# Ranks and one-hot rows moved into attention, and padding products on TensorE behind it

## The chip, the cores and the metric

The kernel runs on one core of a Trainium2 chip. The metric is the device time of one execution in microseconds (us). The engines are TensorE (PE, matrix products), VectorE (DVE), ScalarE (ACT), GpSimd (POOL) and SyncE (SP, which here issues DMAs).

## What is computed

One pre-norm transformer layer on x of 4 x 1024 tokens of width 128, all in float32. Both halves add to the residual:

```python
x = x + attn(layernorm(x))      # 16 heads of 8, a window of 7 keys around each token
x = x + moe(layernorm(x))       # 8 experts of width 512, each token goes to its best 2

def moe(x):                     # x: T x 128
    probs = softmax(x @ gate_w + gate_b)
    top_w, top_idx = top_k(probs, 2)
    top_w = top_w / sum(top_w)
    h = silu(x @ w1[e]) * (x @ w3[e])      # for each expert e
    out_e = h @ w2[e]
    return sum over the 2 chosen e of top_w * out_e
```

The attention weights of a head are also multiplied by 7 positional factors, which a small network computes from cw1 to cb3 ("connection" below).

## The kernel before

**Attention** works on 8 chunks of 512 tokens in a software pipeline. Each engine runs a list of stages per iteration i, in an order written out by hand for three phases: FILL (i = -9 to -1), STEADY (0 to 5) and DRAIN (6 to 11). `on(stage, i + k)` runs a stage for chunk i + k if there is one. The engines meet at semaphores only. For chunk c the stages are: `ln1` (statistics on DVE, their scaling on POOL, the normalised rows on ACT), `turn` and `project` (transposes and three projections on PE, `xnT_out` and `qkv_out` on ACT), `qk` (products of queries with shifted keys, four of seven on DVE, three on POOL), `score` on PE, `scoresT_out`, `turn_scores`, `softmax_a`, `exp`, `weigh` (POOL), `softmax_b`, `turn_fw`, `fwT_out`; `spread_pair` on PE with `pvs` on DVE and `add` on POOL, four times; `out_unit` five times on PE into ps_att; `residual` (DVE), `ln2` (three engines), `turn2`, `x2nT_out`, `choose` (logits), `gate` (best two and their indices), `gap_out`, `weights` and `weight_2`. SP then stores the rows with their two weights to DRAM (`token_rows`), for a later gather. The small network runs as `connect_1` to `connect_6` during FILL. `choices` turns the indices into 0/1 marks per expert, for four chunks at a time (`chosen`, `either`).

Beside it the expert weights come in: SP loads w1 and w3 of an expert into one of four buffers (`load_w`), ACT rounds them to w_hi (`w_hi_out`), POOL subtracts to get w_lo (`split_w`), and a buffer is loaded again once its w_lo is made.

**The middle stage** sorts the 8192 (token, choice) pairs by expert into 71 tiles of 128 places. When all chunks are through, PE counts with two products (L1184), DVE scans the counts and finds the place of each pair in small steps (L922 to L942). Then for each of 64 groups of 128 pairs two one-hot matrices are made: `part_hot` (128 x 128, which row of a tile; shared out to ACT, POOL and DVE by `PART_BY`) and `tile_hot` (128 x 71, which tile; DVE, L950), the second also times the row number (L954). 64 products of the two (L1195) give a table: for each place the tile and the row that its token comes from. DVE turns it into addresses (L958 to L967), and sets `table_read`.

**The expert tiles.** For each of the 71 tiles POOL gathers 128 rows (L501), PE transposes them (L1207), multiplies three times each with w1 and w3 in split precision (L1222 to L1224), ACT and DVE make silu times product, PE transposes (L1231) and multiplies with w2 (L1240), ACT scales (L686), POOL scatters to `parts` (L508). At the end `parts` is loaded, added to x and stored.

**Memory.** `attn_mem` holds keys, values, queries and the score products in attention, then the one-hot matrices and the table's steps, and at the end `parts`. w_hi and w_lo have memory of their own.

## Time and profile before

| | us |
|---|---|
| median of 3 runs (lowest, highest) | 437.33 (435.84, 437.61) |
| the profiled execution | 436.32 |
| its span, first to last instruction | 434.4 |
| PE busy in it | 362.3 (83%) |
| DVE busy | 259.9 (60%) |
| ACT busy | 207.1 (48%) |
| POOL busy | 275.1 (63%) |
| mean granted TensorE clock | 0.915 of 2.4 GHz |

Times below are from the profiled execution and count from its first instruction. Attention lasts until 160.4 us, the middle stage until the first tile at 203.3, the expert tiles until 410.7. An engine's busy time doesn't say what bounds a stage; the waits between the engines do. PE's products are pipelined, so the duration of a group holds the latency of its last one. The granted clock is 1.00 at 2.4 GHz and 0.50 at 1.2 GHz.

### The profile page before, as it was taken

The page shows a single profiled execution, that of the slowest core. Times are in us where ns is not written, and L with a number is a line of the kernel's source. Part 1 is how long each engine was busy: PE and PEld are TensorE (multiplying, and loading weights), DVE is VectorE, ACT ScalarE, POOL GpSimd, SP SyncE. Part 2 cuts the span into 40 slices and gives each one's busy share as a digit, 9 for nine tenths or more (in the row PEclk, how much of TensorE's full clock was granted, in tenths as well). Part 3 has the DMA queues.
Part 4 walks back from the last instruction along what each step waited for, and adds up shares of the span by engine and source line. Part 5 has one row for each costly group of instructions (what it writes and reads, how often), then busy time and mean ns, then how long its engine had stood idle before and what let it go on. Part 6 is the DMA issues. An engine that isn't in the chain of part 4 may idle for free.

```text
span 434.4 us, 7823 instructions
## 1 busy us (share of the span) xinstructions
PE 362.3 (83%) x2210; PEld 272.0 (63%) x2210; DVE 259.9 (60%) x770; ACT 207.1 (48%) x440; POOL 275.1 (63%) x321
## 2 busy tenths in 40 slices
PE   5687999999988893154999999999999999999700
PEld 2232546645646672042888888888888888888600
DVE  3588787787887653994545445445445454444155
ACT  2763454464326434580555555555555555455400
POOL 3698789787684561595366676666766766666400
PEclk9889999999999985565999999999999999999955
DMA  5506301110221111001011111111111111111089
GB/s 160 163 1 175 124 26 48 26 46 28 73 74 31 45 49 28 22 0 32 25 45 50 44 50 49 45 50 46 49 49 44 51 50 37 50 44 50 25 268 317
DMA packets 26966, 28.15 MB, mean 65 GB/s; under 512 B 3680, under 2 KB 21472, under 8 KB 26928
## 3 DMA queue, kind: packets, MB, share of 16 engines
q1 hardware_dynamic: 21536, 17.48, 13.7%
q0 software_dynamic: 4544, 9.39, 7.8%
q10 hardware_dynamic: 848, 0.80, 0.7%
q8 instruction: 21, 0.34, 0.3%
q14 instruction: 17, 0.14, 0.1%
HBM read 18.71 MB, written 8.95 MB: 64 GB/s over the span
## 4 chain that ended last, share of the span: by engine, by line
PE 67%; DVE 9%; POOL 7%; DMA 6%; issue 4%; ACT 3%; SPq 2%; ACTq 0%; POOLq 0%; DVEq 0%
PE ps_att L1240 13%; PE ps_fw L1231 7%; PE ps_att L1117 7%; PE ps_pair L1102 6%; PE ps_proj L1044 4%; PE ps_proj L1222 4%; PE ps_pair L1222 4%; PE ps_proj L1223 4%; PE ps_pair L1224 4%; PE ps_pair L1223 4%; PE ps_proj L1224 4%; PE ps_score L1056 3%; DVE attn_mem L950 3%; DMA xn_mem<-token_rows,slot_meta 2%; DMA attn_mem<-parts 2%
## 5 line engine op out<-in xcount | busy, mean ns | idle before, releaser
L508 POOL DMA_INDIRECT parts<-values,slot_meta x71 | 70.0, 986 | 51.6 <-ACT values L686 50.7
L501 POOL DMA_INDIRECT xn_mem<-token_rows,slot_meta x71 | 69.3, 975 | 27.1 <-issue 21.0
L1001 DVE TENSOR_TENSOR soft_b<-soft_a,ps_pair 128x512 f32<-128x512 f32 x71 | 48.8, 687 | 53.4 <-ACT soft_a L673 48.4
L1240 PE MATMUL ps_att<-w_sb,hidT 128*128 x568 | 75.2, 275 | 0.6 <-ACT values L686 0.5
L1240 PEld LDWEIGHTS ps_att<-w_sb,hidT 128*128 128x128 f32 x568 | 69.0, 192 | 0.9 <-issue 0.9
L673 ACT ACTIVATE soft_a<-ps_proj 128x512 f32<-128x512 f32 x71 | 42.5, 598 | 45.2 <-PE ps_proj L1224 45.2
L679 ACT COPY hidT<-ps_fw 128x512 f32<-128x512 f32 x71 | 41.6, 586 | 38.1 <-PE ps_fw L1231 37.9
L981 DVE CAST x_hi<-ps_tr 128x128 fp32r<-128x128 f32 x71 | 20.7, 291 | 51.1 <-PE ps_tr L1207 51.1
L1117 PEld LDWEIGHTS ps_att<-wo_sb,values 128*128 128x128 f32 x320 | 39.9, 199 | 9.9 <-POOL values L428 5.0
L1117 PE MATMUL ps_att<-wo_sb,values 128*128 128x128 f32 x320 | 43.0, 286 | 3.0 <-POOL values L428 3.0
L842 DVE TENSOR_TENSOR values<-ps_pair,attn_mem 128x1024 f32<-128x1024 f32 (+1 forms) x32 | 34.9, 1090 | 13.4 <-PE ps_pair L1102 8.9
L1231 PE MATMUL ps_fw<-ident,soft_b 128*128 128x128 f32 x284 | 42.5, 272 | 0.0
L1231 PEld LDWEIGHTS ps_fw<-ident,soft_b 128*128 128x128 f32 x284 | 35.4, 140 | 9.7
L1102 PE MATMUL ps_pair<-fwT,spread 32*128 32x512 f32 x112 | 36.0, 640 | 2.1 <-DVE values L842 2.1
L686 ACT ACTIVATE values<-ps_att,coef 128x128 f32<-128x128 f32 x71 | 26.1, 368 | 23.1 <-PE ps_att L1240 23.1
L1222 PE MATMUL ps_proj<-w_hi,x_hi 128*128 x71 | 34.6, 488 | 0.0
L422 POOL TENSOR_TENSOR attn_mem<-attn_mem 128x512 f32<-128x512 f32 x24 | 29.3, 1239 | 2.3 <-PE ps_score L1056 1.4
L1044 PE MATMUL ps_proj<-xnT,wqkv 128*128 128x512 f32 x48 | 26.6, 681 | 4.6 <-ACT attn_mem L571 3.0
L438 POOL TENSOR_TENSOR w_lo<-w_raw_mem,w_hi 128x512 fp32r<-128x512 f32 x16 | 20.6, 1288 | 13.9 <-ACT w_hi L612 13.9
L1222 PE MATMUL ps_pair<-w_hi,x_hi 128*128 x71 | 28.5, 401 | 0.0
L1223 PE MATMUL ps_proj<-w_lo,x_hi 128*128 x71 | 28.4, 400 | 0.0
L1223 PE MATMUL ps_pair<-w_lo,x_hi 128*128 x71 | 28.3, 399 | 0.0
(142 smaller groups left out, 643.7 us busy)
## 6 DMA issues: line engine op xcount, KB each, us to landing
w_raw_mem<-in_w SPq DMA_DIRECT2D x16, 256.0 KB, 3.0
attn_mem<-parts SPq DMA_DIRECT2D x8, 512.0 KB, 7.4
token_rows<-x2n SPq DMA_DIRECT2D x8, 260.0 KB, 3.2
x_tok<-in_x SPq DMA_DIRECT2D x8, 256.0 KB, 3.4
out_y<-x_tok SPq DMA_DIRECT2D x8, 256.0 KB, 5.4
xn_mem<-token_rows,slot_meta POOLq DMA_INDIRECT x71, 2.5
parts<-values,slot_meta POOLq DMA_INDIRECT x71, 2.3
w_raw_mem<-in_conn ACTq DMA_DIRECT2D x1, 504.9 KB, 4.0
```

Of the source, the lines that this page charges most:

```text
L501: nc.gpsimd.indirect_dma_start(out=xg[r], out_offset=None, in_=token_rows[:, :], in_offset=bass.IndirectOffsetOnAxis(ap=slot_meta[:, s, 0: ...
L508: nc.gpsimd.indirect_dma_start(out=parts[:, :], out_offset=bass.IndirectOffsetOnAxis(ap=slot_meta[:, s, 2:3].bitcast(U32), axis=0), in_=y[ ...
L673: nc.scalar.activation(sil[:, r % 2, :], ps_gate[r % 2][:], ACT.Silu).then_inc(silu_done, 1)
L679: nc.scalar.copy(hidT[:, r % 2, :], ps_hid[:]).then_inc(hidT_ready, 1)
L1001: nc.vector.tensor_tensor(hid[:, r % 2, :], sil[:, r % 2, :], ps_up[r % 2], ALU.mult).then_inc(hid_ready, 1)
L1044: nc.tensor.matmul(ps_proj[n % 2][:], wqkv[:, j, :], xnT[:], start=True, stop=True).then_inc(projected, 1)
L1102: last = nc.tensor.matmul(ps_pair[:, k, :], spread[rows, odd, :], fwT[rows, :], start=True, stop=True, tile_position=(at * 2 * H, 0))
L1117: last = nc.tensor.matmul(ps_att[:, t * D:(t + 1) * D], pv[:, UNITS[u], t * P:(t + 1) * P], wo_sb[:], start=(u == 0 and t == 0), stop=(u = ...
L1222: nc.tensor.matmul(dst[r % 2], x_hi[:, r % 2, :], hi, start=True, stop=False)
L1223: nc.tensor.matmul(dst[r % 2], x_hi[:, r % 2, :], lo, start=False, stop=False)
L1231: last = nc.tensor.transpose(ps_hid[:, j * P:(j + 1) * P], hid[:, r % 2, j * P:(j + 1) * P], ident[:])
L1240: last = nc.tensor.matmul(ps_y[:, 0:D], hidT[:, r % 2, j * P:(j + 1) * P], w2_sb[:, bass.ds(e, 1), j, :].rearrange("p a d -> p (a d)"), st ...
```

## The change

- **Ranks per chunk.** `choices` runs for each chunk. A new PE stage `rank` counts, for each pair of the chunk, how many pairs before it chose the same expert, with a running total (`carry`), into a corner of ps_pair; the last chunk's also gives the totals. A new DVE stage `places` turns the ranks into a tile offset and a row. `spread_pair` waits until the ranks three chunks back have been read.
- **part_hot per chunk, on ACT.** `gaps` (eight Abs), `mark_hots` (two Relu) and `tile_hots` (four Relu) make the one-hot row matrices of a chunk in two scalings: one times the own row number, with 128 more for the second choice, and one times the token tile's number. They have memory of their own.
- **After attention** DVE needs only the first tile of each expert: five steps on eight numbers, one product with `chosen`, one sum, and then `tile_hot`, eight wide comparisons. The table is now 128 products of 71 columns, two for each group (before 64 of 142). Reading it takes fewer steps. An unused place now gathers row 0, the one row of zeros.
- **Padding products** (`keep_clock`): 16 before the last `turn2`, 3 before the last `choose`, 9 before the last `rank`, 18 before the table and 14 behind it. Each is 128 x 128 by 512 columns into ps_proj and nobody reads the result.
- **w_lo in attn_mem.** It takes the place of keys, queries and score products. SP therefore waits for all score products and loads w1 and w3 a second time, in four DMAs of 1 MB, between the row store of chunk 2 and `load_w(12)`; POOL subtracts in place (`split_lo`), 16 times in iterations 7 to 11. The four load buffers are free again once w_hi is made.
- **Order.** The lists of all four engines in all three phases are written anew. On PE `connect` moves from i = -3 to i = -5, ahead of `project(0)`; on DVE pair 0 of `qk` is done an iteration earlier; in DRAIN ACT does `w_hi_out` and half of `gaps` ahead of `exp` and `x2nT_out`.

```diff
+            def keep_clock(n):
+                pe.wait_ge(qkv_ready, 3 * NC)
+                pe.wait_ge(w_hi_ready, 1)
+                for _ in range(n):
+                    nc.tensor.matmul(ps_proj[0][:], w_hi[:, 0, 0, 0:P], w_hi[:, 0, 0, :], start=True, stop=True)
...
+            def rank(c):
+                if c == NC - 1:
+                    keep_clock(9)
+                pe.wait_ge(choices_made, c + 1)
...
+                pe.wait_ge(pv_ready, min(len(PAIRS) * (c + LAG) + 3, len(PAIRS) * NC))
+                upper, every = (count_w16[:, j, :] for j in range(2))
+                if c == NC - 1:
...
+                    nc.tensor.matmul(ps_count[:, 0:E], every, carry[:], start=True, stop=False)
+                    for t in range(NT):
+                        last = nc.tensor.matmul(ps_count[:, 0:E], every, either[:, t, :], start=False, stop=(t == NT - 1))
+                    last.then_inc(counted, 1)
...
+            def places(c):
+                dve.wait_ge(ranks_done, c + 1)
...
+                nc.vector.tensor_copy(place[:, c], place_i[:, 1:3]).then_inc(places_ready, 1)
...
+                if c == 2:
+                    sp.wait_ge(scored, 2 * NC)
+                    for q in range(4):
+                        es = slice(q % 2 * (E // 2), (q % 2 + 1) * (E // 2))
+                        sp.dma_start(w_lo_raw[:, q // 2, es, :], (w1, w3)[q // 2][es].rearrange("e p f -> p e f")).then_inc(lo_loaded[q], 16)
...
             for i in DRAIN:
+                on(ln1, i + 6)
                 on(xnT_out, i + 5)
                 on(scoresT_out, i + 2)
+                on(w_hi_out, i)
+                on(gaps, i - 4, 0)
+                on(exp, i + 1)
+                on(x2nT_out, i - 2)
+                on(gaps, i - 4, 1)
+                on(mark_hots, i - 4)
+                on(qkv_out, i + 4)
+                on(tile_hots, i - 4)
                 on(gap_out, i - 2)
+                on(fwT_out, i + 1)
                 on(ln2, i - 1)
...
+            keep_clock(18)
+            for c in range(NC):
+                pe.wait_ge(part_hot_ready, c + 1)
+                pe.wait_ge(hots_ready, c + 1)
+                for n in range(K * NT):
+                    for j in range(2):
+                        last = nc.tensor.matmul(ps_count[:, j * SLOTS:(j + 1) * SLOTS], part_hot[:, c, j, n, :], tile_hot[:, c, n, :],
+                                                start=(c == 0 and n == 0 and j == 0), stop=(c == NC - 1 and n == K * NT - 1), skip_group_check=True)
             last.then_inc(table_done, 1)
+            keep_clock(14)
```

## Rows read from the trace of the kernel before

**Rows 1.** Busy time by stretch: from:to us, length, busy us (instructions), granted clock, DMA.

```profile
38.37:100.71 62.34, 62.34 (x351) 33.84 (x351) 48.01 (x105) 29.31 (x61) 52.01 (x57) 1.00 0.26 76
101.48:116.35 14.87, 13.57 (x90) 8.24 (x90) 12.86 (x35) 5.85 (x16) 11.29 (x13) 1.00 0.21 54
...
156.00:157.00 1.00, 1.00 (x6) 1.00 (x6) 0.71 (x2) 0.77 (x2) 1.00 (x2) 0.50 0.00 0
...
160.38:203.33 42.95, 13.34 (x92) 10.31 (x90) 31.55 (x154) 20.22 (x53) 21.20 (x34) 0.57 0.06 16
203.33:410.73 207.40, 205.37 (x1348) 180.90 (x1348) 98.30 (x281) 109.83 (x213) 134.47 (x138) 0.99 0.17 45
410.73:434.40 23.67, 0.00 (x0) 0.00 (x0) 11.07 (x16) 0.36 (x1) 0.97 (x1) 0.53 0.87 271
```

**Rows 2.** The chain that ended last, attention to first tile: start us, us, what.

```profile
167.82 1.89 PE ps_fw L1090 x8
...
172.72 0.62 PE ps_score L1184 x2
...
178.98 1.44 DVE attn_mem L950 x8
...
195.29 1.14 PE ps_score L1195 x8
...
198.63 1.52 POOL xn_mem L501
...
203.33 0.48 PE ps_tr L1207
203.81 0.43 PE ps_proj L1222
...
208.84 0.23 PE ps_proj L1222
```

**Rows 3.** PE in order of time: start us, us, instruction, [idle before it, releaser].

```profile
108.97 1.16 PE L1117 MATMUL ps_att<-wo_sb,values 128*128 128x128 f32 x8 [1.30 <-POOL values L428]
...
116.06 2.84 PE L1117 MATMUL ps_att<-wo_sb,values 128*128 128x128 f32 x24
...
126.44 1.06 PE L1056 MATMUL ps_score<-attn_mem,heads 128*32 128x512 f32 x6
...
146.69 1.13 PE L1102 MATMUL ps_pair<-fwT,spread 32*128 32x512 f32 x4
...
155.77 4.57 PE L1117 MATMUL ps_att<-wo_sb,values 128*128 128x128 f32 x24
...
186.26 3.00 PE L1195 MATMUL ps_score<-attn_mem 128*128 128x142 bf16 x24 [2.46 <-ACT attn_mem L667]
...
191.74 0.68 PE L1195 MATMUL ps_score<-attn_mem 128*128 128x142 bf16 x8 [1.12 <-DVE attn_mem L954]
```

**Rows 4.** ScalarE (ACT) in order of time, same columns.

```profile
137.34 0.58 ACT L583 ACTIVATE soft_a<-soft_a 128x448 f32<-128x448 f32 x1 [1.48 <-DVE soft_a L787]
...
179.02 2.44 ACT L663 ACTIVATE values<-iota,slot_part 128x128 bf16<-128x128 bf16 x8 [7.56 <-DVEq L942]
181.49 1.06 ACT L667 ACTIVATE attn_mem<-values 128x1024 bf16<-128x1024 bf16 x1
```

**Rows 5.** VectorE (DVE) in order of time, same columns.

```profile
14.92 1.18 DVE L721 COPY c_rep<-c_out 112x128 f32<-112x128 f32 x1
...
177.03 1.01 DVE L936 TENSOR_REDUCE slot<-soft_b 128x64 f32<-128x512 f32 x1
178.07 0.19 DVE L937 CAST slot_i<-slot 128x64 int32<-128x64 f32 x1
...
198.32 0.73 DVE L969 TENSOR_TENSOR attn_mem<-need_upto,iota 1x568 f32<-1x568 f32 x1
```

**Rows 6.** GpSimd (POOL) in order of time, same columns.

```profile
14.74 1.28 POOL L408 TENSOR_TENSOR x_tok<-x_tok,bo_sb 128x512 f32<-128x512 f32 x1 [2.29 <-DMA reset<-in_reset]
...
153.00 1.29 POOL L438 TENSOR_TENSOR w_lo<-w_raw_mem,w_hi 128x512 fp32r<-128x512 f32 x1
```

**Rows 7.** SyncE's queue in order of time, same columns.

```profile
36.08 5.50 SPq L349 DMA_DIRECT2D token_rows<-zero_rows  x1
```

**Rows 8.** DMA issues: KB each and us to landing.

```profile
w_sb<-in_w SPq DMA_DIRECT2D x1, 0.5 KB, 10.2
```

**Rows 9.** Busy time in one us behind that load, columns as in rows 1.

```profile
44.00:45.00 1.00, 1.00 (x5) 0.50 (x4) 0.86 (x1) 0.58 (x1) 1.00 (x2) 1.00 1.13 347
```

More of the change, by code:

```diff
@@ L370, in _ @@
             nc.gpsimd.memset(neg_half[:], -0.5)
+            nc.gpsimd.memset(ones[:], 1.0)
             nc.gpsimd.memset(fwT[:], 0.0)
@@ L637, in _ @@
+                on(fwT_out, i + 1)
+                on(gap_out, i - 2)
+                on(ln2, i - 1)
+                on(tile_hots, i - 4)
+            for i in DRAIN:
+                on(ln1, i + 6)
                 on(xnT_out, i + 5)
                 on(scoresT_out, i + 2)
+                on(w_hi_out, i)
+                on(gaps, i - 4, 0)
+                on(exp, i + 1)
+                on(x2nT_out, i - 2)
+                on(gaps, i - 4, 1)
+                on(mark_hots, i - 4)
+                on(qkv_out, i + 4)
+                on(tile_hots, i - 4)
@@ L639, in _ @@
                 on(gap_out, i - 2)
-                on(w_hi_out, i)
+                on(fwT_out, i + 1)
                 on(ln2, i - 1)
-            for i in DRAIN:
-                on(scoresT_out, i + 2)
-                on(xnT_out, i + 5)
-                on(exp, i + 1)
-                on(ln1, i + 5)
-                on(x2nT_out, i - 2)
-                on(w_hi_out, i)
-                on(qkv_out, i + 4)
-                on(gap_out, i - 2)
-                on(ln2, i - 1)
-                on(fwT_out, i + 1)
@@ L858, in _ @@
             for i in FILL:
-                on(qk, i + 2, 0)
-                on(gate, i - 2)
-                on(residual, i - 1)
-                on(ln2, i - 1)
+                on(pvs, i, 2)
+                on(pvs, i, 3)
+                on(weights, i - 3)
+                on(places, i - 3)
+                on(choices, i - 3)
+                on(residual, i - 1)
+                if i == -1:
+                    consts()
+                on(softmax_a, i + 1)
+                on(qk, i + 2, 1)
@@ L882, in _ @@
+            for i in STEADY:
+                on(qk, i + 2, 1)
+                on(pvs, i, 0)
+                on(residual, i - 1)
+                on(softmax_a, i + 1)
+                on(ln2, i - 1)
+                on(pvs, i, 1)
+                on(ln1, i + 7)
+                on(weights, i - 3)
                 on(softmax_b, i + 1)
-                if i == -2:
-                    connect_6()
                 on(pvs, i, 2)
-                on(pvs, i, 0)
-            for i in STEADY:
-                on(qk, i + 2, 0)
-                on(qk, i + 2, 1)
-                on(residual, i - 1)
+                on(choices, i - 3)
+                on(gate, i - 2)
+                on(pvs, i, 3)
+                on(qk, i + 3, 0)
+                on(places, i - 3)
@@ L891, in _ @@
+            for i in DRAIN:
+                on(choices, i - 3)
                 on(pvs, i, 0)
                 on(softmax_a, i + 1)
+                on(residual, i - 1)
                 on(weights, i - 3)
@@ L895, in _ @@
                 on(ln2, i - 1)
+                on(pvs, i, 2)
                 on(softmax_b, i + 1)
-                on(pvs, i, 2)
-                on(ln1, i + 7)
+                on(qk, i + 3, 0)
                 on(gate, i - 2)
                 on(pvs, i, 3)
-                on(choices, i - 2)
-            for i in DRAIN:
-                on(weights, i - 3)
-                on(residual, i - 1)
-                on(pvs, i, 0)
-                on(softmax_a, i + 1)
-                on(pvs, i, 1)
-                on(qk, i + 2, 0)
-                on(ln2, i - 1)
-                on(pvs, i, 2)
-                on(qk, i + 2, 1)
-                on(gate, i - 2)
-                on(softmax_b, i + 1)
-                on(pvs, i, 3)
-                on(ln1, i + 7)
-                on(choices, i - 2)
@@ L919, in _ @@
[L919 to L925 removed]
+                on(ln1, i + 7)
@@ L1143, in _ @@
+                on(turn, i + 5)
+                on(spread_pair, i, 1)
+                on(spread_pair, i, 3)
+                on(turn_fw, i + 1)
+                on(out_unit, i, 2)
                 on(score, i + 2, range(FIRSTS, WIN))
+                on(rank, i - 3)
+                if i == -5:
+                    connect()
+                on(spread_pair, i, 2)
             for i in STEADY:
                 on(spread_pair, i, 0)
+                on(out_unit, i - 1, 4)
                 on(turn_scores, i + 1)
+                on(turn2, i - 2)
```

415 lines of the change are left out of this document (213 added, 202 removed).

## The prediction

> **What bounds the kernel now.** I read the profile in five steps. First the busy time of each engine over stretches that I cut at the stages [rows 1]. From 38.37 to 100.71 us TensorE (PE) is busy in all of the time: attention is bound by it. From 101.48 to 116.35, one iteration without a projection, PE has 13.57 of 14.87 us and VectorE (DVE) 12.86: two engines close together. From 160.38 to 203.33 PE works 13.34 of 42.95 us at a mean clock of 0.57. From 203.33 to 410.73 the 71 expert tiles keep PE busy 99% of the time, 2.92 us a tile, and the last stretch is DMA and DVE. The diff leaves these last two as they are, so the time is decided before 203.33.
>
> Second, the chain of work that ended last, through the 43 us between attention and the first tile [rows 2]. It runs through one engine at a time: residual and norm of chunk 7, its logits (last product ends at 169.71), the choices, the counts at 172.72, 5.6 us of small DVE steps, 16.3 us of one-hot rows up to 195.25, eight products, 1.9 us to read the table, 5.0 us from the end of that to the first tile's rows, and the tile at 203.33. DVE carries most of it.
>
> Third, PE's instructions in order [rows 3], for product prices at both clock levels. Fourth, the prices on ACT, DVE and POOL, and what POOL does to DVE [rows 4 to 6]. Fifth, what SyncE's DMA queue does with a long load [rows 7 to 9].
>
> **Base of the sum.** The profiled execution took 436.32 us (span 434.44 and 1.9 around it); the median of the three runs is 437.33, so 1.0 is added at the end. Under 0.5% (2.2 us) I call no change; that is about what a measurement of this kernel can tell.
>
> **Filling the pipeline: +0.8.** connect() now stands on PE ahead of the first projection. It needs c_rep, which needs the two Gelus and a copy of 1.18 us [rows 5]; that puts the first projection about 2 us later, but chunk 2's statistics are still held by the bias load, so some 0.5 is left when chunk 2 is projected. consts() gets five more small linked DVE instructions (0.2 each [rows 5]) and stands ahead of softmax_a(0); I count 1.2 us later at turn_fw(0), of which 0.5 comes back because turn(4) is then done. Bounds 0 and +2.5.
>
> **Ranks inside attention: +1.7.** Each chunk gets choices and places on DVE: ten small instructions, 2.0 us by the small ones' 0.2 [rows 5]. On PE it gets five narrow products, under 0.12 us each by the bf16 ones at the lower clock [rows 3], some 0.45. In iterations 0 to 3 PE is the bound and only rank(0) is in them: +0.5. In iterations 4 and 5 DVE needs 12.86 + 2.0 and the gaps that its links leave, about 15.4 against 14.87: +0.6 each. The two POOL subtractions of an iteration (1.29 each [rows 6]) leave it. That removes PE's 1.30 us wait for the pair sum [rows 3], but DVE is then what remains. Bounds 0 (DVE's idle 2 us take it all) and +4.
>
> **Weights loaded again: +4.1.** w_lo now lies over the keys, so SyncE waits for the last score products (126.44 plus 1.06 in the old trace [rows 3]; about 130 with the terms above) and then puts 4.2 MB ahead of the loads of weights 12 and 13. The load of w2, 2.1 MB by the code, tells what that means: it took 10.2 us to land [rows 8], the next issue on the queue was held for 5.50 us [rows 7], and at 44 us, where the weights behind it move, the rate is 347 GB/s [rows 9]. 4.2 MB at that rate are 12 us, so weights 12 and 13 land at about 143.5. ACT comes to w_hi_out(6) at about 139, and that copy now stands ahead of exp(7) and x2nT_out(4), as half of gaps(2) does. exp(7), at 137.34 in the old trace [rows 4], comes at about 146.5; behind it wait POOL's weigh(7), DVE's softmax_b(7), gate(4) through x2nT, and on PE choose(4) with spread and output of chunk 6. fwT_out(7) also stands behind the marks of chunk 2 (5.2 us of ACT a chunk: eight Abs in 2.44, two Relus of 512 at 0.6, four of 256 at 0.4, from the 1.06 for 1024 [rows 4]). Worked through in program order, spread_pair(7, 0) comes 6.5 us later than 146.69, 2.4 of them already counted. Bounds 0 and +12 (at twice w2's 10.2 us the load takes 20, 8 longer).
>
> **End of attention: -1.7.** The last 24 output products took 4.57 us at the lower clock; the same 24 took 2.84 at the full one [rows 1, 3]. The order around them is another now, and I take the full clock. Bounds 0 and -1.7. Attention then ends at 160.4 + 0.8 + 1.7 + 4.1 - 1.7 = 165.3.
>
> **From there to the first tile: -8.5.** In us from the end of attention (old: 43.0):
> - Residual, norm statistics, POOL's moments: 4.0, as before.
> - ACT's ln2(7) stands behind gaps(4, 1), the marks of chunk 4 (3.9 together) and gap_out(6), five short ones, 1.0: it ends at 7.9, old 5.7.
> - Transposes at full clock 0.5; gaps(5, 0) 1.2 and the copy 0.6 on ACT; logits 1.0, where the old ones took 1.89 at the lower clock [rows 2]: 10.6 (11.2 with the links), old 9.4.
> - gate(7) 1.3, places(6) 1.6 and choices(7) 0.4 on DVE, rank(7) 0.8 on PE: 14.7. ACT meanwhile does the rest of chunk 5's marks and gap_out(7), also to 14.7, and weights(7) waits for that: 14.9.
> - places(7): 16.1. Five steps on eight experts 1.05, place_of 0.7, its sum 1.0 (1011 ns for the same 512 elements), slot_tile 0.2: 19.1. The first of eight tile_hot groups (568 elements, 0.65 to 0.73 by the 1x568 row) [rows 5]: 19.8. This replaces 16.3 us.
> - The table: 128 products with a weight load each. Eight of the old took 0.68 at the full clock, 85 ns each with the last one's latency in it, 24 took 3.00 at the lower, 125 [rows 3]. In a longer run the latency counts once; taking half of the lower clock's and a little, I use 68: 8.7 us, to 28.5. DVE's last group is done at 24.3 and ACT's marks of chunk 7 at 25.1, so PE sets it. Bounds 5 (71 columns where the old had 142) and 15.5.
> - Reading the table, four linked steps 1.0, then gather as before, 5.0 [rows 2]: 34.5, against 43.0.
>
> The padding products cost nothing where PE waits. One takes 0.23 at the full clock, as the experts' 512-column products do [rows 2]: 16 before turn2(7) are 3.7 us in a gap of 5, three 0.7, nine 2.1, eighteen 4.1 in 5.1, fourteen 3.2 in 6. At the lower clock they cost twice that, and then 18 of them (7.7) are 2.6 longer than their cover. POOL's sixteen subtractions are now in its order at iterations 7 to 11, between ln2 and weight_2. ln2(7) is reached before its statistics are; weight_2(7) waits for weights(7), and the row store of chunk 7 lands some 4 us after it, long before the gathers.
>
> **POOL's subtractions beside DVE: +1.5.** c_rep's copy of 128 elements took 1.18 us while POOL's addition of 1.28 us ran beside it; a small DVE cast with POOL idle took 0.19 [rows 5, 6]. Some seven subtractions lie beside places(6), choices(7) and places(7). I take one and a half of these waits; bounds 0 and +7. The Trainium skill (SBUF — State Buffer, Who interferes with whom) says that a DVE instruction with two SBUF inputs, or in a two-port mode, and a GpSimd one that reads SBUF exclude each other for a whole instruction; the copy's row agrees, and by the rule alone the term would be nearer its upper bound.
>
> **First tiles: -1.5.** The first two tiles ran at the lower clock, from 203.33 until near 207.3 (from 208.84 a product takes 0.23, half of what it took before [rows 2]): 1.95 us of loss. The padding ends about 3 us before the first rows are there, so most but not all of it comes back. Bounds 0 and -1.95.
>
> **Sum.** 0.8 + 1.7 + 4.1 - 1.7 - 8.5 + 1.5 - 1.5 = -3.6: 432.7 for a profiled execution, 433.7 as a median; I say 433.5.
>
> **Rivals.**
> A, the load is hidden. If ACT reaches w_hi_out(6) after the weights land, or chunk 7 has slack there, 4.1 falls away: about 429. For it: ACT was busy only 5.85 of 14.87 us in such an iteration [rows 1], and I placed its arrival. Against: an issue behind w2 was held [rows 7].
> B, the clock stays low; this is the one that ends slower. The price is at the table: 15.5 instead of 8.7, 2.6 of padding without cover, 1.4 at the transposes and logits, 1.5 at the tiles: +12, 446; with only the table's part low, 441. It decides once over 40% of the table is at the lower level. For it: the 24 products from 155.77 ran at the lower clock though PE had no idle time ahead of them [rows 1, 3]. Against: long dense stretches (38 to 100, 210 to 300) were at the full one [rows 1].
> C, each of the seven subtractions blocks a DVE step for its whole length: 5.5 more than my term, 439. For it: the copy's row [rows 5, 6]. Against: many of DVE's small steps read one tile or PSUM.
> D, the change moves the work and does not shorten it: ACT, with 5.2 us more a chunk, is late everywhere and the tail's gain is all spent before 165: 437.
>
> **Chances.** My forecast (430.5 to 436) 0.40, A 0.22, B 0.15, C 0.15, D 0.08. Faster: most of the forecast and A, 0.56. Same: the forecast's upper end, most of C, D: 0.23. Slower: B and the rest of C, 0.21. The range 425 to 442 takes in A with a gain in the fill and B's smaller form. The likeliest case alone has 430.5 to 436.
>
> **What would show it.** In the new profile: DVE over 14.5 us in the iterations without projection; ACT idle before w_hi with a DMA as releaser at 139 to 144; attention's last output product at 163 to 167; 43.0 us becoming 33 to 37; the table's 128 products in 8 to 10 us at clock 1.0; the first tile at clock 1.0. If ACT doesn't wait, A holds; if the granted clock is 0.5 at the table, B; if DVE's small steps take over 1 us, C.

## The result and the profile after

The changed kernel took 443.6 us (median of four executions, 441.88 to 444.14), the kernel before, on the same chip, 437.47. The ratio is 1.011, 95% interval 1.006 to 1.015: **slower by about 6 us** (1.1%), where 433.5 was predicted and 425 to 442 was the range. The profiled execution took 443.37, its span is 441.8 against 434.4. Four of the executions profiled later (after_again, conn_back, best_one, before_padded), and six of the seven of the kernel before in the first call below, lie 1.5% or more above the fastest of their kernel, with the clock of PE low for longer.

To see where the 7.4 us of span come from I mark the same places in both traces: the start of the turn of fw(c) for each chunk c (PE, ps_fw<-ident,soft_b), the last output product, and the first product of the first tile.

| stretch | before | after | difference |
|---|---|---|---|
| start to turn of fw(0) | 38.4 | 42.1 | +3.7 |
| fw(0) to fw(5) | 77.2 | 77.2 | 0.0 |
| fw(5) to fw(6), iteration 5 | 14.9 | 17.9 | +3.0 |
| fw(6) to fw(7), iteration 6 | 14.8 | 24.4 | +9.6 |
| fw(7) to the last output product | 15.1 | 13.6 | -1.5 |
| from there to the first tile | 43.1 | 37.1 | -6.0 |
| the rest | 231.0 | 229.6 | -1.4 |

The windows of the changed kernel that answer to [rows 1], iterations 5, 6 and 7, the interval, and the tiles with 1.8 us behind the last tile's product, which ended at 417.7; columns as there:

```profile
119.29:137.20 17.91, 16.89 (x94) 9.90 (x93) 13.98 (x44) 11.31 (x29) 7.75 (x11) 0.82 0.25 67
137.20:161.57 24.37, 19.98 (x102) 15.34 (x102) 14.32 (x53) 13.34 (x37) 5.53 (x8) 0.71 0.57 204
161.57:175.14 13.57, 12.62 (x87) 8.80 (x86) 9.39 (x33) 11.68 (x31) 9.47 (x12) 1.00 0.07 20
175.14:212.12 36.98, 26.49 (x234) 21.16 (x232) 28.61 (x99) 27.83 (x73) 20.11 (x23) 0.91 0.09 27
212.12:419.50 207.38, 204.91 (x1348) 180.80 (x1348) 98.25 (x281) 110.13 (x213) 135.70 (x139) 0.99 0.18 46
```

In the first line PE works 16.89 of 17.91 us at a mean clock of 0.82: that is where iteration 5 lost its 3 us. In another execution of the same kernel (after_again, below), in which the clock stayed at 1.00 through this iteration, it took 14.96. In the second, 204 GB/s of DMA and 4.4 us of idle PE.

**The load and the wait.** SyncE's queue, then two pieces of the chain that ended last, then ACT, in order of time:

```profile
133.34 2.99 SPq L369 DMA_DIRECT2D attn_mem<-in_w  x4
136.37 3.10 SPq L349 DMA_DIRECT2D w_raw_mem<-in_w  x2
```

```profile
136.37 12.44 DMA w_raw_mem<-in_w
148.83 0.63 ACT w_hi L627 x2
```

```profile
141.47 1.69 ACT L648 ACTIVATE part_hot<-gap_to,iota 128x256 bf16<-128x256 bf16 x4
148.83 1.23 ACT L627 CAST w_hi<-w_raw_mem 128x512 fp32r<-128x512 f32 x2 [5.67 <-DMA w_raw_mem<-in_w]
149.96 1.27 ACT L636 ACTIVATE gap_to<-iota,place 128x128 bf16<-128x128 bf16 x4
151.14 0.56 ACT L598 ACTIVATE soft_a<-soft_a 128x448 f32<-128x448 f32 x1
```

The four loads of 1 MB go out at 133.34, weights 12 and 13 behind them at 136.37, and these land at 148.83. ACT is through with its other work at 143.2 and idles 5.67 us. exp(7), the last line, stands behind the copy.

**The interval.** PE (some rows left out), then the chain through DVE:

```profile
178.25 1.64 PE L1140 MATMUL ps_fw<-gw_sb,x2nT 128*128 128x8 f32 x8 [2.68 <-ACT x2nT L610]
...
179.88 6.46 PE L1062 MATMUL ps_proj<-w_hi 128*128 128x512 f32 x16
186.18 0.60 PE L1124 MATMUL ps_fw<-ident,x2n 128*128 128x128 f32 x4
...
193.25 4.33 PE L1062 MATMUL ps_proj<-w_hi 128*128 128x512 f32 x18
200.70 5.32 PE L1269 MATMUL ps_score<-attn_mem,part_hot 128*128 128x71 bf16 x128 [3.11 <-DVE attn_mem L995]
205.85 3.45 PE L1062 MATMUL ps_proj<-w_hi 128*128 128x512 f32 x14
...
212.21 0.50 PE L1297 MATMUL ps_proj<-w_hi,x_hi 128*128 x1
...
213.71 0.63 PE L1298 MATMUL ps_pair<-attn_mem,x_hi 128*128 x1
```

```profile
183.14 1.21 DVE place_i L884
184.35 1.25 DVE place_i L885
...
190.29 1.22 DVE carry L876
193.95 0.73 DVE place_i L883
194.70 1.22 DVE place_i L884
196.02 1.15 DVE place L886
...
199.80 5.37 DVE attn_mem L995 x8
```

These steps work on 8 or 16 elements of a partition. The same steps took 0.17 us each in iterations 4 and 5, without subtractions; in [rows 5] a cast of that kind took 0.19. POOL at the time:

```profile
180.56 5.01 POOL L456 TENSOR_TENSOR attn_mem<-attn_mem,w_hi 128x512 fp32r<-128x512 f32 x4
186.33 0.21 POOL L446 TENSOR_TENSOR x2n<-gap_exp,x2n 128x4 f32<-128x4 f32 x1 [0.76 <-DVE x2n L893]
186.49 4.99 POOL L456 TENSOR_TENSOR attn_mem<-attn_mem,w_hi 128x512 fp32r<-128x512 f32 x4
193.19 0.21 POOL L446 TENSOR_TENSOR x2n<-gap_exp,x2n 128x4 f32<-128x4 f32 x1 [1.71 <-DVE x2n L893]
193.34 3.80 POOL L456 TENSOR_TENSOR attn_mem<-attn_mem,w_hi 128x512 fp32r<-128x512 f32 x3
```

One subtraction takes 1.25 us, and each long step of DVE lies beside one. The 16.3 us of one-hot rows of before have become 5.4, and the table's 128 products follow DVE's groups closely.

### The profile page after: what moved, and what is told of

The parts are those of the page before. It is cut to its first block, busy times and chain, and to the rows that moved or that the text cites. A ratio compares the mean times of both kernels' runs of the same rounds, so it can differ in the third digit from the quotient of the medians.

```text
span 441.8 us, 8258 instructions
## 1 busy us (share of the span) xinstructions
PE 384.7 (87%) x2376; PEld 289.1 (65%) x2376; DVE 265.4 (60%) x764; ACT 236.0 (53%) x516; POOL 258.5 (59%) x298
## 4 chain that ended last, share of the span: by engine, by line
PE 69%; DVE 14%; DMA 8%; ACT 3%; issue 3%; SPq 2%; POOL 0%; ACTq 0%; POOLq 0%; DVEq 0%
PE ps_att L1315 14%; PE ps_fw L1306 7%; PE ps_pair L1154 6%; PE ps_att L1169 6%; PE ps_proj L1090 5%; PE ps_proj L1297 4%; PE ps_pair L1297 4%; PE ps_pair L1299 4%; PE ps_proj L1299 4%; PE ps_proj L1298 4%; PE ps_pair L1298 4%; PE ps_score L1102 3%; DMA w_raw_mem<-in_w 3%; PE ps_fw L1140 2%; PE ps_tr L1282 2%
## 5 line engine op out<-in xcount | busy, mean ns | idle before, releaser
L714 ACT COPY hidT<-ps_fw 128x512 f32<-128x512 f32 x71 | 41.6, 586 | 37.6 <-PE ps_fw L1306 37.5
L1169 PEld LDWEIGHTS ps_att<-wo_sb,values 128*128 128x128 f32 x320 | 43.0, 211 | 13.3 <-issue 9.8
L441 POOL TENSOR_TENSOR values<-values 128x512 f32<-128x512 f32 x16 | 20.4, 1273 | 48.9 <-DVE values L903 48.9
L1169 PE MATMUL ps_att<-wo_sb,values 128*128 128x128 f32 x320 | 47.4, 301 | 0.4 <-DVE x_tok L910 0.3
L1154 PE MATMUL ps_pair<-fwT,spread 32*128 32x512 f32 x112 | 37.9, 657 | 2.9 <-DVE values L903 2.0
L1299 PE MATMUL ps_proj<-w_hi,x_lo 128*128 x71 | 28.4, 400 | 0.0
L1299 PE MATMUL ps_pair<-w_hi,x_lo 128*128 x71 | 28.4, 400 | 0.0
```

What stands on the lines that cost most here:

```text
L714: nc.scalar.copy(hidT[:, r % 2, :], ps_hid[:]).then_inc(hidT_ready, 1)
L1154: last = nc.tensor.matmul(ps_pair[:, k, :], spread[rows, odd, :], fwT[rows, :], start=True, stop=True, tile_position=(at * 2 * H, 0))
L1169: last = nc.tensor.matmul(ps_att[:, t * D:(t + 1) * D], pv[:, UNITS[u], t * P:(t + 1) * P], wo_sb[:], start=(u == 0 and t == 0), stop=(u = ...
L1299: nc.tensor.matmul(dst[r % 2], x_lo[:, r % 2, :], hi, start=False, stop=True).then_inc(done, 1)
```

## The experiments

Each call of up to four kernels ran on one chip beside the kernel before. Its median was 446.66 in the first call (load_first, no_padding, consts_later, short_split), 440.09 in the second (after_again, conn_back, ranks_twice, best_one), 442.27 in the third (load_first_again, act_order, best_two, before_padded) and 443.97 in the last. Totals of different calls compare only to within some us; stretches of traces are firmer. For the first call there are medians and no interval, and its total of the kernel before is high, so its kernels are judged by stretches. The kernels' line numbers differ by a few.

### The load

**load_first.** The last four weights are loaded ahead of the four loads of 1 MB:

```diff
             for c in range(NC):
-                for n in range(6 + 2 * c, min(8 + 2 * c, 2 * E)):
+                for n in range(6 + 2 * c, 8 + 2 * c) if c < 3 else ():
                     load_w(n)
...
                 if c == 2:
                     sp.wait_ge(scored, 2 * NC)
+                    for n in range(12, 2 * E):
+                        load_w(n)
```

> The changed kernel, with SyncE issuing the weight loads 12 to 15 ahead of the wait for the score products and the four 1 MB loads, and nothing else changed. Theory 1 (the big load holds ACT's w_hi copy, and with it exp(7) and the copy for the logits of chunk 4): ACT's idle 5.67 us before w_hi in iteration 6 is gone, turn_fw(7) follows turn_fw(6) after 15 to 18 us where it took 24.4, and the kernel takes 435 to 438 us (443.6 for the changed kernel). Theory 2 (TensorE's lower clock in iterations 5 and 6 is the main loss and the wait only lies beside it): ACT's wait is gone but the lower clock stays, and less than 3 us are won, 441 to 443.

434.39 us (431.36 to 437.32) beside 446.66 (439.7 to 450.78) of the kernel before; span 432.3. The row of ACT that shows it, without an idle time ahead of the copy:

```profile
141.00 1.69 ACT L650 ACTIVATE part_hot<-gap_to,iota 128x256 bf16<-128x256 bf16 x4
142.59 1.12 ACT L629 CAST w_hi<-w_raw_mem 128x512 fp32r<-128x512 f32 x2
143.62 1.28 ACT L638 ACTIVATE gap_to<-iota,place 128x128 bf16<-128x128 bf16 x4
145.66 0.58 ACT L600 ACTIVATE soft_a<-soft_a 128x448 f32<-128x448 f32 x1 [0.76 <-DVE soft_a L829]
```

fw(6) to fw(7) took 16.8 us instead of 24.4, 7.6 less. Not all of it is time in which PE waits: PE's idle time in the iteration fell from 4.39 to 0.27 us, and its busy time from 19.98 to 16.5, because the second low-clock stretch, which began at 151.5 behind the wait, is gone too. The window of load_first, columns as in [rows 1]:

```profile
136.80:153.60 16.80, 16.53 (x102) 12.41 (x102) 12.41 (x43) 13.28 (x37) 5.50 (x8) 0.83 0.79 282
```

All seven traces with the old order of loads show ACT waiting for these weights (4.6 to 8.8 us) and 23.5 to 27.2 us from fw(6) to fw(7); five of the six with the new order show no such wait and 14.1 to 17.5. (The sixth, best_one, has another wait.) The 14.1 is act_order's, with the clock at 1.00 through the iteration (and one more change in ScalarE's order), below the 14.8 of the kernel before. So the wait and the lower clock account for this stretch's loss. The interval stayed at 37.2.

**load_first_again**, in another call:

> The kernel with the last four weights loaded ahead of the 4 MB once more, to see how much of its 2.7% lead over the kernel before was the clock of that one call. Theory (the wait for the weight copy on ScalarE in iteration 6 is worth 9 us of the changed kernel): 432 to 437 us, at least 6 us under the changed kernel's 443.6. Rival: the clock's low stretches shift from call to call by more than that; then it takes 438 to 443, though ScalarE still shows no wait ahead of the copy.

433.99 us; ratio 0.981 (0.970 to 0.991). So the lead over the kernel before is no matter of one call.

### The padding

**no_padding.** All of the unread products left out:

```diff
-                for _ in range(n):
+                for _ in range(0):
                     nc.tensor.matmul(ps_proj[0][:], w_hi[:, 0, 0, 0:P], w_hi[:, 0, 0, :], start=True, stop=True)
```

> The changed kernel without any of the 60 padding products. They are read by nobody, so the output is the same. If padding pays: the tail from the last output product to the first tile, 37.1 us with it, gets 2 to 4 us longer, with the logits of chunk 7 and the table's products at the lower clock. If padding costs (its 16 products ran at the lower clock for 6.46 us and ended 1.1 us after the rows of chunk 7 were there, and the first tiles ran at the lower clock all the same): the tail is the same or 1 us shorter, 442.5 to 444.

449.76 us (445.09 to 454.11), span 444.3. The kernel before took 446.66 in that call, so by the total it is undecided what the padding is worth. The granted clock was 0.5 from 182.3 to 206.2, so for most of the table, whose 128 products still took only 7.04 us:

```profile
200.31 7.04 PE L1269 MATMUL ps_score<-attn_mem,part_hot 128*128 128x71 bf16 x128 [7.11 <-DVE attn_mem L995]
```

The interval was 36.4, against 37.1 with the padding, but this mark misleads. In no_padding the last output products ran at the lower level and ended 15.5 us behind the turn of fw(7) instead of 13.6, but ScalarE, whose ln2(7) starts the chain to the first tile, did not wait for them: in both traces its wait was for VectorE (2.51 and 2.50 us). From the end of ln2(7) (184.95 without the padding, 185.06 with it) to the first product of the first tile it was 28.1 us without and 27.2 with. The padding saves some 0.9 us there, although its 16 products ahead of the last `turn2` ran at the lower level and ended 1.1 us after the rows were ready.

What is behind the first product took 231.3 against 229.6. This is not the padding's work. The clock was low for the first 3.4 us of the tiles in both, and the fourth tile's first product came 7.9 us behind the first tile's in both. The 1.7 us lie in single longer tiles later: two near the end took 3.83 and 3.97 us where the changed kernel has 3.19 and 3.29. In load_first the clock stayed up and the same distance was 6.3. First product of the first and of the fourth tile in after, no_padding and load_first:

```profile
212.21 0.50 PE L1297 MATMUL ps_proj<-w_hi,x_hi 128*128 x1
220.06 0.48 PE L1297 MATMUL ps_proj<-w_hi,x_hi 128*128 x1
```

```profile
213.02 0.79 PE L1297 MATMUL ps_proj<-w_hi,x_hi 128*128 x1
220.88 0.48 PE L1297 MATMUL ps_proj<-w_hi,x_hi 128*128 x1
```

```profile
204.32 0.50 PE L1299 MATMUL ps_proj<-w_hi,x_hi 128*128 x1
210.63 0.48 PE L1299 MATMUL ps_proj<-w_hi,x_hi 128*128 x1
```

Of the 13 traces with padding six show 6.3 and seven 7.7 to 7.9; the kernel before has 8.0 (203.46 to 211.44). So where the clock holds after the padding, the first tiles gain some 1.6 us, and where it doesn't, nearly nothing.

**before_padded.** The same five groups in the kernel before, nothing else:

```diff
+                if c == NC - 1:
+                    keep_clock(16)
                 pe.wait_ge(x2n_ready, c + 1)
...
+            keep_clock(14)
             pe.wait_ge(ffn_loaded, 16)
```

> The kernel before with the changed kernel's unread products (16, 3, 9, 18 and 14) in the same places and nothing else changed. Theory: they end the low-clock stretches of the tail (27.3 and 13.7 us in the kernel before) early, but the steps there wait for VectorE and ScalarE, so the interval of 43.1 us from the last output product to the first tile product shortens by 1 to 3 us, and the total is 433 to 437. Rival: the products stand in front of rows that are ready, or the clock stays low through them as it did in the changed kernel; interval and total unchanged or up by 1 to 2 us.

439.38 us (434.48 to 447.81, ten executions) against 442.27; ratio 0.993 (0.987 to 1.000). The interval was 41.3 instead of 43.1, as the theory had it (1 to 3 shorter): the logits of chunk 7 ended 8.1 us behind the last output product instead of 9.4. The total stayed above the 433 to 437 expected. The profiled execution, 444.64, shows something else. The attention's program in it is that of the kernel before, yet the granted clock fell to 0.5 from 125.0 to 138.7 us, and the turn of fw(6) came 19.8 us after that of fw(5) instead of 14.9:

```profile
123.74 1.16 PE L1128 MATMUL ps_att<-wo_sb,values 128*128 128x128 f32 x8 [1.30 <-POOL values L428]
124.73 1.01 PE L1085 MATMUL ps_fw<-ident,x2n 128*128 128x128 f32 x4
125.67 2.07 PE L1113 MATMUL ps_pair<-fwT,spread 32*128 32x512 f32 x4
```

A fall like the one that cost iteration 5 its 3 us is thus one that the attention of before can have as well.

### The ranks

**ranks_twice.** Each group of five rank products is issued twice:

```diff
+                for _ in range(2):
-                nc.tensor.matmul(ps_rank, upper, either[:].rearrange("p t e -> p (t e)"), start=True, stop=False, skip_group_check=True)
+                    nc.tensor.matmul(ps_rank, upper, either[:].rearrange("p t e -> p (t e)"), start=True, stop=False, skip_group_check=True)
...
```

> The changed kernel with each chunk's group of five rank products issued twice (the second group overwrites the first, so the output is the same). Theory: the rank products lie in time in which TensorE waits for VectorE or GpSimd, and the turns of fw(1) to fw(5) keep their distances of 13.7 to 16.8 us to within 0.3 us: total 443 to 445. Rival 1: they lie on the path, and each iteration from 3 on grows by the group's 0.5 to 1 us, fw(5) by 1 to 3 us, total 446 to 450. Rival 2: the more densely TensorE works in the attention, the earlier its clock falls; then the low-clock stretch that began at 131 us begins at 115 us or lasts longer than 10.2 us, and the total is 445 to 449.

443.29 us; ratio 1.009 (1.002 to 1.016), as the changed kernel in the same call (below). The turns of fw stood at 41.6, 55.3, 70.7, 87.5, 103.8 and 118.8: distances of 13.7 to 16.8, 0.1 from the changed kernel's. The clock fell at 130.6 for 10.2 us, as it had at 131.1. The second group cost nothing, so the rank products have room there, and doubling them did not move the fall of the clock.

**after_again**, the changed kernel in that call:

> The changed kernel once more, beside the three others of this call on one chip, so that they have it to be compared with. It should take 441 to 446 us, 1.0 to 1.5% over the kernel before, with the low-clock stretch of the attention (share 0.5) again starting between 125 and 135 us, 9 to 11 us of wait for the weight copy on ScalarE in iteration 6, and an interval between the last output product and the first tile product near 37 us.

443.91 us; ratio 1.009 (1.001 to 1.016). The size of the loss is confirmed. In its profiled execution the clock was low from 115.9 for 3.4 us, in iteration 4, which took 16.5 us where the first trace has 15.0, and from 146.6 for 37.5 us. ScalarE waited 8.06 us for the weight copy (9 to 11 expected) and the interval was 35.0 (37 expected).

### The fill

**consts_later.** consts() behind softmax_a instead of ahead of it:

```diff
+                on(softmax_a, i + 1)
                 if i == -1:
                     consts()
-                on(softmax_a, i + 1)
```

> The changed kernel with the constants made behind softmax_a(0) on DVE and not ahead of it. Theory (the constants and their extra small steps, 3.5 us from 32.0 to 35.5, hold the softmax of chunk 0 and fill the pipeline later): turn_fw(0), at 42.1 us, comes 2 to 3 us earlier and the whole kernel is 2 to 3 us faster, 441. Rival (DVE has the same sum of work before turn_fw(0), only in another order, or something else is late next): below 0.7 us, 443 to 444.

446.76 us (442.6 to 446.99) beside 446.66 of the kernel before. The turn of fw(0) came at 40.3 instead of 42.1, that of fw(1) at 55.6 instead of 55.8. The casts in consts took 0.22 and 0.29 there, 1.28 and 1.37 in the changed kernel, where POOL worked beside them:

```profile
31.95 1.28 DVE L761 CAST iota<-iota 128x128 bf16<-128x128 f32 x1
33.16 1.37 DVE L762 CAST count_w<-w_raw_mem 128x256 bf16<-128x256 f32 x1
...
35.47 0.62 DVE L824 TENSOR_REDUCE top_score<-ps_tr 128x64 f32<-128x448 f32 x1
```

What was won was lost again: PE waited 2.39 us for softmax_b, and a low-clock stretch of 3.4 us began at 40.8, behind the turn; in the changed kernel it lay ahead of it, from 38.9.

**conn_back.** The connection network's product behind the first projection again:

```diff
-                if i == -5:
-                    connect()
                 on(spread_pair, i, 2)
+                if i == -4:
+                    connect()
```

(and the reduction on DVE, connect_4, moved from i = -5 to -4)

> The changed kernel with the product of the small connection network put back behind the first projection on TensorE, and VectorE's reduction of it one step later. Theory: TensorE stood idle from 11.6 to 13.1 us for that network while xnT was ready at 12.6, so the first projection starts some 1 us earlier and the turn of fw(0) 0.5 to 1.5 us earlier; the total falls by at most that, 442 to 443. Rival: the start is set by the loads and by ScalarE's order of work, the product was only placed in an idle time, and fw(0) stays within 0.3 us of 42.1; total unchanged at 443.6.

445.1 us (440.68 to 450.75); ratio 1.003 (0.994 to 1.012), beside 443.91 of the changed kernel. Its trace and that of after_again are alike in the places of the low clock, so they can be laid side by side up to the turn of fw(0). The first projection began at 12.26 instead of 13.30, and the turn of fw(0) at 41.1 instead of 41.2. The rival held: that place costs 0.1 us at most.

### GpSimd beside VectorE

**short_split.** Each subtraction on POOL works on 8 of its 512 columns, so the low halves of the weights are wrong in the rest:

```diff
-                nc.gpsimd.tensor_tensor(w_lo[:, m, e, :], w_lo_raw[:, m, e, :], w_hi[:, m, e, :].bitcast(F32),
+                nc.gpsimd.tensor_tensor(w_lo[:, m, e, 0:8], w_lo_raw[:, m, e, 0:8], w_hi[:, m, e, 0:8].bitcast(F32),
```

> The changed kernel with POOL's sixteen subtractions cut to 8 of 512 columns, so most of w_lo stays unsubtracted; the number of instructions and all waits are the same. Theory (a subtraction and a small DVE step exclude each other): DVE's steps in places and choices between 172 and 197 us, of which some took 0.6 to 1.25 us, take 0.2 each, and the tail of 37.1 us gets 4 to 7 us shorter: 437 to 440. Rival (ACT's marks and the chain's own length set the tail): under 1.5 us, 442 to 443.6.

438.75 us (436.79 to 440.71), span 437.5; the interval 32.3 instead of 37.1. DVE's steps, those that took 1.21 and 1.25 above:

```profile
180.46 0.17 DVE L884 TENSOR_SCALAR place_i<-place_i 128x8 int32<-128x8 int32 x1
180.54 0.16 DVE L885 TENSOR_SCALAR place_i<-place_i 128x8 int32<-128x8 int32 x1
```

The subtractions beside DVE cost 4.8 us by this mark. Counted from the turn of fw(7) the gain is 2.8 (50.6 to 47.8): in this trace the last 24 output products ran at the lower level, 4.50 us instead of 2.92, and ACT waited 1.57 us for PE behind them. Adding that wait gives 4.4, an estimate of the gain without this disturbance.

**act_order.** load_first, and ScalarE copies x2n out of PSUM ahead of |place|:

```diff
             for i in DRAIN:
...
-                on(gaps, i - 4, 0)
                 on(exp, i + 1)
                 on(x2nT_out, i - 2)
+                on(gaps, i - 4, 0)
```

> load_first with one thing more: in the drain ScalarE turns x2n out of PSUM ahead of the four |place| activations instead of behind them. Theory: in the changed kernel that copy stood 1.2 us behind the activations, which waited 2.5 us for VectorE, and TensorE waited 2.7 us for it; so the interval from the last output product to the first tile product falls by 1 to 3 us from 37.2. Rival: the wait only moves on, to the ranks of the last chunk, and the interval stays within 0.7 us of 37.2.

434.92 us; ratio 0.978 (0.967 to 0.989); interval 36.8. The rival held.

**best_one.** load_first, act_order's edit, and the subtractions elsewhere: 2 in iteration 6, 5 in 7, the rest behind a wait for the ranks:

```diff
+                if i == 6:
+                    split_lo(2)
+                if i == 7:
+                    split_lo(4)
+                if i in (8, 9):
+                    pool.wait_ge(places_ready, i - 2)
+                    split_lo(i - 4)
```

> load_first plus two rearrangements of the drain: GpSimd's 16 subtractions start as soon as their weights lie there (2 in iteration 6, 5 in iteration 7) and the other 9 each wait until VectorE is through with the ranks of that iteration, and ScalarE turns x2n out of PSUM ahead of the four |place| activations. Theory (the port that VectorE's short integer and bf16 steps share with GpSimd): VectorE's steps in the places of chunks 5 to 7 go back to 0.17 to 0.22 us, and the interval from the last output product to the first tile product falls from 37.2 to 32 to 34 us, so 430 to 432 against load_first's 434.4 where the kernel before took 446.7. Rival: GpSimd's waits put its own ln2 steps late and take the gain back, interval 36 to 38 us, time as load_first's.

444.23 us (439.67 to 459.63). Theory and rival both missed: it is 9.8 us over load_first's median of the first call. POOL stood at the first subtraction until its weights had landed, with an attention step of chunk 6 behind it:

```profile
144.37 2.49 POOL L460 TENSOR_TENSOR attn_mem<-attn_mem,w_hi 128x512 fp32r<-128x512 f32 x2 [8.00 <-DMA attn_mem<-in_w]
146.81 1.27 POOL L443 TENSOR_TENSOR values<-values 128x512 f32<-128x512 f32 x1
```

And its waits for the ranks stood ahead of the weights (L448) whose row store ln2(7) needs. It is the mistake of the load once more, on another queue. The profiled execution, 459.63, also has 37.5 us of low clock from 146.4.

**best_two.** No subtraction waits for a load; 3 behind the ranks of chunk 4, 4 behind those of chunk 5, and the last 4 beside the one-hot rows of tiles:

```diff
+                if i == 8:
+                    pool.wait_ge(places_ready, 5)
+                    split_lo(3)
...
+            pool.wait_ge(hots_ready, 1)
+            split_lo(4)
```

> act_order plus GpSimd's 16 subtractions placed where they wait for no load and hold up no other work: 4 and 1 in iteration 7, 3 behind VectorE's ranks of chunk 4, 4 behind those of chunk 5, 4 behind the first one-hot rows of tiles. Theory (the shared port, 4.8 us): VectorE's short steps in the ranks of chunks 5 to 7 take 0.17 to 0.22 us each, and the interval is 31 to 33.5 us, the total 427 to 432. Rival: it is other waits that set this interval once the order on ScalarE is right, and it is within 1 us of act_order's.

435.7 us; ratio 0.982 (0.974 to 0.991); interval 38.3, so theory (31 to 33.5) and rival (within 1 of act_order's 36.8) both missed. DVE's ranks of chunks 4 to 7 now took 0.16 to 0.22 a step and the one-hot rows began at 189.5, but there the price was paid on both engines; DVE, then POOL:

```profile
189.52 9.67 DVE L1000 TENSOR_TENSOR attn_mem<-iota,slot_tile 128x568 bf16<-128x568 bf16 x8
```

```profile
190.35 6.91 POOL L460 TENSOR_TENSOR attn_mem<-attn_mem,w_hi 128x512 fp32r<-128x512 f32 x4 [4.31 <-DVE attn_mem L1000]
```

9.67 us instead of 5.37, 6.91 instead of 4.95.

**best_three.** These four moved into times in which DVE waits, and ln2(7) on ScalarE ahead of chunk 4's tile marks (on POOL 1 in iteration 6, 6 in iteration 7, 2 behind the ranks of chunk 4, then as shown):

```diff
                 if i == 9:
                     pool.wait_ge(places_ready, 6)
+                    split_lo(4)
...
                 on(mark_hots, i - 4)
+                if i == 8:
+                    on(ln2, i - 1)
```

> best_two with the four subtractions that lay beside the one-hot rows of tiles moved into times in which VectorE waits or works on f32 (1 in iteration 6, 6 in iteration 7, 2 behind the ranks of chunk 4, 4 and 3 around the weights of chunk 6), and ScalarE's ln2 of the last chunk ahead of its one-hot rows of tiles. Theory (port): the one-hot rows start near 187 to 190 and take 5.4 us instead of 9.7, the last chunk's turn comes 1 to 2.5 us earlier, and the interval from the last output product to the first tile product is 31 to 34 us; total 427 to 432. Rival: the row store that ln2 waits for, or TensorE's clock, sets it instead, and the interval stays at 36 to 38 us.

432.07 us (431.01 to 434.45); ratio 0.979 (0.968 to 0.989); span 430.9, interval 33.6. With all the work done, 3.5 of the 4.8 us are back (counted from the turn of fw(7), 3.2: 50.6 to 47.4; what the two moves on ScalarE add is not separated), and it is the fastest of all the kernels. The step to load_first (434.39 and 433.99, in other calls) is 2 us, which the spread of the executions nearly covers.

## Why the prediction was wrong

Term by term, predicted and measured, in us:

- **Fill: +0.8 predicted, +3.7 measured.** The bound above was 2.5. The connection network cost nothing at the turn of fw(0) (conn_back). The constants stood ahead of softmax_a for 3.5 us, because the two casts took 2.65 beside POOL; and softmax_a itself would have been ready some 1 us later than before, since the scores' second half and their turn came 1.3 later. That the constants are the cause for the pipeline as a whole is not shown: consts_later gained 1.8 at fw(0) and 0.2 at fw(1). The clock was low for 10.0 us ahead of fw(0), against 6.8 in the kernel before, and what that cost there was not tested.
- **Ranks: +1.7 predicted, 0.0 measured** over fw(0) to fw(5). DVE's busy time in iteration 4 rose to 13.98 of 15.03 us, not over 14.5 as forecast, and PE waits for it only 1.02 us (in place of 1.30 for POOL's sum [rows 3]).
- **The clock in iteration 5: not in the sum, +3.0 measured.** PE ran at 0.5 from 131.1 to 141.3. The sum had no term for the clock inside attention.
- **Weights loaded again: +4.1 predicted, +9.6 measured.** This is the step that failed. The mechanism was as described: load ahead of the weights, ACT idle before w_hi, exp(7) behind it. Two things were mis-sized. The landing was placed 5.3 us too early, and the term held only waiting, where most of the loss is PE working at its lower level: idle time rose by 3.2 us over the kernel before (1.2 to 4.4 us) and busy time by 6.4 (13.6 to 20.0), at a mean clock of 0.71. With the order of loads turned round, 7.6 of the 9.6 are gone (load_first). I had the loads go out at 130 and land by 143.5. They went out at 133.3, as the score products ended 5.8 later than before and not 2.5, and from there it took 15.5 us to the landing, where 12 at 347 GB/s [rows 9] and an issue were counted. exp(7) came at 151.1, not 146.5. PE waited 4.11 us for x2nT behind it, and the clock was low from 151.5 for 10.2 us.
- **End of attention: -1.7 predicted, -1.5 measured.** The clock was 1.00 there.
- **Interval: -7.0 (-8.5 and +1.5 for POOL) predicted, -6.0 measured**, with two errors against each other:

| us from the last output product | predicted | after | short_split | best_three |
|---|---|---|---|---|
| ln2(7) ends | 7.9 | 9.9 | 7.9 | 6.5 |
| logits of chunk 7 end | 10.6 | 13.6 | 11.5 | 11.2 |
| one-hot rows of tiles begin | 19.1 | 24.7 | 19.8 | 20.0 |
| table ends | 28.5 | 30.9 | 26.8 | 28.0 |
| first tile's product | 34.5 | 37.1 | 32.3 | 33.6 |

  Without the subtractions the working by rows holds to within 1 us up to the one-hot rows. The table was mis-sized: 8.7 us with PE as its limit, where it took 5.3 and followed DVE, 42 ns a product instead of 68. The subtractions were mis-sized the other way, 1.5 for 4.8 (4.4 by the estimate above). This is rival C's mechanism, at 3.3 more than the term where C had 5.5. The padding before `turn2` cost 1.1 as well: the prediction had this overhang, at the lower clock, only for the 18 products ahead of the table.
- **First tiles: -1.5 predicted, -0.1 measured** up to the fourth tile (8.0 before, 7.9 after): the clock was low again from 213.0 for 3.4 us. Where it stayed up (load_first, 6.3) the gain was 1.7. This step was right in size, and failed because the clock fell again. The other 1.2 of the table's -1.4 came mostly from single long tiles further on (3.68 and 3.89 us before, 3.19 and 3.29 after), which the prediction had at nothing and whose cause is open.

The sum misses by 11.0: fill 2.9, ranks -1.7, clock in iteration 5 3.0, the load 5.5, the interval 1.0, and 0.3 in the last two, where the long tiles hid most of the first tiles' miss. With the order of the loads turned round the kernel took 434.39 and 433.99, next to the forecast of 433.5; that is errors that cancel, and other calls: there the ratio to the kernel before was 0.981, where the forecast had 0.991.

Of the rivals, A (the load is hidden) was refuted by ACT's 5.67 us; B (the clock stays low at the table) too: the clock was at its upper level through the table, and in no_padding, most of it at the lower level, the table took 7.0 us, not 15.5. Rival D (ScalarE's marks make everything late) did not show: fw(4) to fw(5), with the marks in it, took 15.0 us against 14.9. But the clock did fall elsewhere. I looked for it only where PE had idle time; the row that speaks of a fall without idle time ahead was in my list [rows 1, 3] and I used it for the table alone.

The Trainium skill (SBUF — State Buffer, Who interferes with whom) says that casts, tensor_scalar and tensor_tensor with two SBUF inputs can lock GpSimd out or be locked out, for a whole instruction, and that tensor_reduce never is. The traces agree: place_i, place and carry at 1.2 us, the comparison of 568 elements at 9.67 for eight, but taken and rank_of (reductions) at 0.20 to 0.22 beside the same subtractions, and ranked, whose second input is PSUM, at 0.21. The second of the two place_i steps, issued right behind the first, got through at 0.16 in two of three cases. Against rival C the prediction had set that many small steps read one tile or PSUM. Those that read PSUM did get through, but place_i and place, which read one tile in SBUF, took 1.2.

**What stays open** is what makes the clock fall while PE works nearly without idle time. The places differ between executions of like kernels: 115.6 for 3.4 us and 132.7 for 10.2 in load_first, 130.5 for 10.2 in best_three, 156.0 for 3.4 and 162.8 for 27.3 in the kernel before, 125.0 for 13.7 with the same attention in before_padded. Doubling the rank products did not move it. All 13 traces of the changed kernel and its variants have their first fall after the fill between 115 and 132 us, so this may be a loss that the change brings with it. That is not shown: of the kernel before one execution was profiled, without a fall before 156.0, and of before_padded one, with a fall at 125.0.

## What to carry to other kernels

A load that a later stage needs goes behind the small ones that the running stage waits for; look on each in-order engine (the DMA queue, ScalarE's copy, GpSimd's first subtraction) for what stands behind the instruction that will wait. When long GpSimd work is moved next to a chain of short VectorE steps, price each cast, integer step and two-input step at a whole GpSimd instruction, and move the work to where VectorE waits or reads PSUM. Unread products on TensorE paid little here: some 0.9 us in the interval, and 1.6 at the first tiles in the six of 13 traces in which the clock stayed up behind them. They cost 1.1 where they ran at the lower level and outlasted their cover. When two traces are compared from a mark, check that the mark itself was not moved by the clock.

## What the runs showed of the hardware

- A weight load of 128x128 bf16 with a product of 71 columns costs PE at most 43 ns at the upper clock: in best_two groups of 16 took 0.69 us with idle time between them. At the lower level most of 128 took 55 each (7.04 us in no_padding).
- VectorE and GpSimd slow each other: eight 568-column comparisons 5.37 to 9.67 us, four subtractions 4.95 to 6.91.
- TensorE's granted clock fell to its lower level (1.2 GHz) in a stretch in which PE was busy 16.9 of 17.9 us. The kernel before took 436 to 453 us from one execution to another, at mean clocks of 0.917 (436.56 us) to 0.881 (452.8 us).
